# Second attention of a fused conv and attention stack on eight cores: scores formed in both orientations, no transposed probabilities

## The edit

The scores are formed twice. Once with queries on the partitions, as before (`queries(c)`), for the minima alone. And once with keys on the partitions (`keys(c)`, two products of 128 columns for each chunk of queries, in banks of their own), so that the exponentials come out in the orientation in which the last product needs them. The minima can't be a bias for each partition there, so VectorE writes them negated and rounded to fp32r (`mx2`), and TensorE accumulates them onto the scores with one fp32r product for each chunk (`over_max(c)`), in the form of L481. ScalarE's exponentials read the result without a bias, and their output `p2` is the stationary side of the last product. The transposes, `pt2`, the context products and `ctx2` are gone. The product with the folded output weight comes first instead: `xm2` = `x2` by `mo[:, L2HEAD]`, 129 columns for each chunk, in the place of two fillers, copied by VectorE in one instruction ahead of the minima. Three fillers in front of the transposes become one in front of the last products.

```diff
@@ TensorE
-            keep_clock(2, S2_BANK[0])
+            pe.wait_ge(mo_ready, 1)
+            for c in range(NCH):
+                i = pe.matmul(PS[:, XM2_BANK, (C + 1) * c:(C + 1) * c + C + 1], x2[:, P * c:P * c + P], mo[:, L2HEAD, :],
+                              start=True, stop=True)
+            i.then_inc(xm2_ready, 1)
             pe.wait_ge(q2_done, 1)
-            for c in range(NCH):
+            pe.wait_ge(tok_copied, 2)
+
+            def queries(c):
                 pe.matmul(PS[:, S2_BANK[c], 0:T], q2[:, P * c:P * c + P], x2[:, :], start=True, stop=True).then_inc(s2_ready, 1)
 
-            pe.wait_ge(tok_copied, 2)
-            keep_clock(3, PT2_BANK[0])
+            def keys(c):
+                for k in range(NCH):
+                    pe.matmul(PS[:, ST2_BANK[c], P * k:P * k + P], x2[:, P * k:P * k + P], q2[:, P * c:P * c + P], start=(k == 0), stop=False)
+
+            def over_max(c):
+                pe.wait_ge(max2_done, c + 1)
+                pe.matmul(PS[:, ST2_BANK[c], 0:T], mx2[:, c:c + 1].to_broadcast([P, P]),
+                          ident_r[:, :].unsqueeze(1).to_broadcast([P, NCH, P]), start=False, stop=True).then_inc(st2_ready, 1)
+
+            queries(0)
+            keys(0)
+            queries(1)
+            over_max(0)
+            keys(1)
+            over_max(1)
+            keep_clock(1, Q2_BANK)
+            pe.wait_ge(xm2_done, 1)
             for c in range(NCH):
                 pe.wait_ge(exp2_done, c + 1)
                 for k in range(NCH):
-                    i = pe.transpose(PS[:, PT2_BANK[c], P * k:P * k + P], p2[:, c, P * k:P * k + P], ident)
-                i.then_inc(pt2_ready, 1)
-            for c in range(NCH):
-                pe.wait_ge(pt2_copied[c], 1)
-                for k in range(NCH):
-                    i = pe.matmul(PS[:, CTX2_BANK[c], 0:P], xs[:, 0, k, :], pt2[:, k, P * c:P * c + P], start=(k == 0), stop=(k == NCH - 1))
-                i.then_inc(ctx2_ready, 1)
-            pe.wait_ge(mo_ready, 1)
-            for c in range(NCH):
-                pe.wait_ge(ctx2_copied[c], 1)
-                pe.matmul(PS[:, OUT2_BANK[c], 0:C + 1], ctx2[:, P * c:P * c + P], mo[:, L2HEAD, :], start=True, stop=True).then_inc(out2_ready, 1)
+                    i = pe.matmul(PS[:, OUT2_BANK[c], 0:C + 1], p2[:, c, k, :], xm2[:, k, :], start=(k == 0), stop=(k == NCH - 1))
+                i.then_inc(out2_ready, 1)
@@ ScalarE
             for c in range(NCH):
-                act.wait_ge(min2_done, c + 1)
-                act.activation(p2[:, c, :], PS[:, S2_BANK[c], 0:T], ACT.Exp, scale=-1.0, bias=mn2[:, c:c + 1]).then_inc(exp2_done, 1)
-
-            act.wait_ge(pt2_ready, 1)
-            act.copy(pt2[:, :, 0:P], PS[:, PT2_BANK[0], 0:T].rearrange("p (k t) -> p k t", k=NCH)).then_inc(pt2_copied[0], 1)
-            act.wait_ge(ctx2_ready, 1)
-            act.copy(ctx2[:, 0:P], PS[:, CTX2_BANK[0], 0:P]).then_inc(ctx2_copied[0], 1)
+                act.wait_ge(st2_ready, c + 1)
+                act.activation(p2[:, c, :, :].rearrange("p k t -> p (k t)"), PS[:, ST2_BANK[c], 0:T], ACT.Exp, scale=-1.0).then_inc(exp2_done, 1)
@@ VectorE
             rest_scores(0)
+            dve.wait_ge(xm2_ready, 1)
+            dve.tensor_copy(xm2[:, :, :], PS[:, XM2_BANK, 0:NCH * (C + 1)].rearrange("p (c f) -> p c f", c=NCH)).then_inc(xm2_done, 1)
 
             for c in range(NCH):
                 dve.wait_ge(s2_ready, c + 1)
-                dve.tensor_reduce(mn2[:, c:c + 1], PS[:, S2_BANK[c], 0:T], AX.X, ALU.min).then_inc(min2_done, 1)
+                dve.tensor_reduce(mx2[:, c:c + 1], PS[:, S2_BANK[c], 0:T], AX.X, ALU.min, negate=True).then_inc(max2_done, 1)
             rest_scores(1)
-            dve.wait_ge(pt2_ready, 2)
-            dve.tensor_copy(pt2[:, :, P:T], PS[:, PT2_BANK[1], 0:T].rearrange("p (k t) -> p k t", k=NCH)).then_inc(pt2_copied[1], 1)
-            dve.wait_ge(ctx2_ready, 2)
-            dve.tensor_copy(ctx2[:, P:T], PS[:, CTX2_BANK[1], 0:P]).then_inc(ctx2_copied[1], 1)
```

More of the change, by code:

```diff
@@ L141, in build @@
         a8, x2, q2 = sb("a8", [P, C]), sb("x2", [P, T]), sb("q2", [P, T])
-        mn2 = sb("mn2", [P, NCH])
-        p2, pt2 = sb("p2", [P, NCH, T]), sb("pt2", [P, NCH, T])
-        ctx2 = sb("ctx2", [P, T])
+        mx2 = sb("mx2", [P, NCH], F32R)
+        p2 = sb("p2", [P, NCH, NCH, P])
+        xm2 = sb("xm2", [P, NCH, C + 1])
         rr2 = sb("rr2", [P, NCH])
@@ L203, in build @@
         a8_ready, a8_done, a_ready, ahi_done, alo_done = sems("a8_ready a8_done a_ready ahi_done alo_done")
[L204 to L209, removed]
+        x2_done, q2_ready, q2_done, s2_ready, max2_done, st2_ready, exp2_done = sems(
+            "x2_done q2_ready q2_done s2_ready max2_done st2_ready exp2_done")
+        xm2_ready, xm2_done, out2_ready, out2_added = sems("xm2_ready xm2_done out2_ready out2_added")
         route_ready, rl_done, rexp_done, comb_done, combt_ready, combt_done, b2_ready = sems(
@@ L277, in build @@
         A8_BANK, A_BANK = 0, (2, 3)
-        XT_BANK, Q2_BANK, S2_BANK, PT2_BANK, CTX2_BANK, OUT2_BANK = (0, 5), 1, (4, 5), (6, 7), (0, 1), (4, 5)
+        XT_BANK, XM2_BANK, Q2_BANK, S2_BANK, ST2_BANK, OUT2_BANK = (0, 5), 0, 1, (4, 5), (6, 7), (4, 5)
         ROUTE_BANK, H_BANK, EO_BANK, WF_BANK = 7, (3, 4, 2, 1), (5, 6, 0), 1
```

## What the kernel has to compute

```python
t = t + _L2_attn_ref(_ln_t(t), Wq, bq, Wk, bk, Wv, bv)

def _L2_attn_ref(x, Wq, bq, Wk, bk, Wv, bv):
    q = jnp.einsum('bnd,ed->bne', x, Wq) + bq
    k = jnp.einsum('bnd,ed->bne', x, Wk) + bk
    v = jnp.einsum('bnd,ed->bne', x, Wv) + bv
    att = jax.nn.softmax(jnp.einsum('bne,bme->bnm', q, k), axis=-1)
    return jnp.einsum('bnm,bme->bne', att, v)
```

## Where the time went without the edit

| | us |
|---|---|
| median of 3 runs | 102.97 (102.85 to 102.98) |
| the profiled execution | 103.02 |
| its span on the slowest core | 100.8 |
| spans of the eight cores | 99.0 to 100.8 |
| TensorE busy (with fillers) | 95.7 |
| VectorE busy | 55.9 |
| ScalarE busy | 47.0 |
| GpSimd busy | 26.5 |

### One profiled run, no edit

One profiled execution on the slowest core, in us unless ns is written; L12 is line 12 of the kernel. 1 busy time (PEld: TensorE's weight loads), 2 busy tenths in 40 slices (PEclk: granted clock), 3 DMA queues, 4 the chain that ended last, 5 costly groups with the idle time before them and its releaser, 6 DMA issues.

```text
span 100.8 us, 1871 instructions; the slowest of 8 cores (99.0 to 100.8 us)
## 1 busy us (share of the span) xinstructions
PE 95.7 (95%) x673; PEld 83.1 (82%) x673; DVE 55.9 (55%) x189; ACT 47.0 (47%) x110; POOL 26.5 (26%) x54
## 2 busy tenths in 40 slices
PE   5998999999899999899999999999999999999990
PEld 5845899979565498777999999899999999898880
DVE  0213242405965138465748534594669798798921
ACT  3221100027354433651439365943789787751740
POOL 7561000499999996000000000005000000000000
PEclk9999999999999999999999999999999999999999
DMA  2999999940000000000000000000000000000001
GB/s 47 203 289 308 329 309 345 288 187 7 0 0 0 0 0 7 3 0 0 0 0 0 7 3 0 0 0 0 7 0 0 0 0 0 10 0 0 0 0 52
DMA packets 2058, 6.04 MB, mean 60 GB/s; under 512 B 241, under 2 KB 1026, under 8 KB 1794
## 3 DMA queue, kind: packets, MB, share of 16 engines
q1 hardware_dynamic: 1904, 5.77, 18.8%
q10 hardware_dynamic: 146, 0.16, 0.5%
HBM read 5.80 MB, written 0.13 MB: 59 GB/s over the span
## 4 chain that ended last, share of the span: by engine, by line
PE 88%; DVE 7%; issue 1%; ACT 0%; POOL 0%; DVEq 0%; POOLq 0%
PE PS L376 15%; PE PS L656 8%; PE PS L491 4%; PE PS L738 4%; PE PS L729 4%; PE PS L750 3%; PE PS L481 2%; PE PS L431 2%; PE PS L640 2%; PE PS L741 2%; PE PS L440 2%; PE PS L715 2%; PE PS L645 2%; PE PS L641 2%; PE PS L719 2%; PE PS L716 2%
## 5 line engine op out<-in xcount | busy, mean ns | idle before, releaser
L376 PE MATMUL PS<-zeros 128*128 128x128 f32 x112 | 20.4, 336 | 1.1 <-POOL zeros L311 1.1
L376 PEld LDWEIGHTS PS<-zeros 128*128 128x128 f32 x112 | 18.4, 245 | 2.3 <-issue 1.1
L656 PE MATMUL PS<-w,hT 128*128 128x128 f32 x64 | 8.4, 277 | 0.0
L366 POOL TENSOR_TENSOR xs_hi<-xs,zeros 128x256 fp32r<-128x256 f32 x1 | 0.7, 725 | 29.0 <-DVE xs L1112 29.0
L656 PEld LDWEIGHTS PS<-w,hT 128*128 128x128 f32 x64 | 7.7, 191 | 0.5 <-issue 0.5
L930 ACT ACTIVATE hT<-PS,in_b 128x256 f32<-128x256 f32 x16 | 6.6, 472 | 2.9 <-PE PS L656 2.9
L1199 DVE SCALAR_TENSOR_TENSOR tok<-PS,comb,tok 128x128 f32<-128x128 f32 x16 | 4.9, 347 | 5.3 <-PE PS L656 5.2
L956 ACT ACTIVATE p<-PS,mn 128x256 f32<-128x256 f32 x16 | 6.7, 476 | 1.1 <-DVE mn L1220 0.6
L340 POOL TENSOR_TENSOR wfold<-wraw 128x1143 f32<-128x1143 f32 x3 | 6.3, 2085 | 0.0
L867 ACT ACTIVATE p<-PS 128x1024 f32<-128x1024 f32 x4 | 4.1, 1026 | 4.2 <-PE PS L481 4.2
L359 POOL TENSOR_TENSOR w_lo<-w,w_hi 128x256 fp32r<-128x256 f32 x8 | 5.8, 730 | 0.6
(11 more groups left out here) (260 smaller groups left out, 219.9 us busy)
## 6 DMA issues: line engine op xcount, KB each, us to landing
w<-dram_w SPq DMA_DIRECT2D x2, 1024.0 KB, 14.0
wraw<-dram_wv SPq DMA_DIRECT2D x1, 576.0 KB, 6.8
woT<-dram_wo SPq DMA_DIRECT2D x1, 576.0 KB, 8.0
wraw<-dram_wq SPq DMA_DIRECT2D x1, 576.0 KB, 10.0
wraw<-dram_wk SPq DMA_DIRECT2D x1, 576.0 KB, 10.9
wf1raw<-dram_wf SPq DMA_DIRECT2D x1, 256.0 KB, 14.7
wf<-dram_wf SPq DMA_DIRECT2D x1, 256.0 KB, 14.8
in_a<-dram_a SPq DMA_DIRECT2D x1, 208.0 KB, 3.0
```

Of the source, the lines that this page charges most:

```text
L376: pe.matmul(PS[:, bank, 0:P], zeros[:, 0:P], zeros[:, 0:P], start=True, stop=True)
L656: i = pe.matmul(PS[:, bank, at:at + C], hT[:, e % 2, hc, P * c:P * c + P], w2[:, e, hc, :], start=(hc == 0), stop=(hc == HC - 1))
```

## A guess before measuring

The bound was taken to be a latency chain through the stage's second half on the slowest core. Steps leaving it, less 0.44 and 0.42 added, plus 0.07 saved, gave 1.1 us: 103.02 to 101.9, range 101.6 to 102.4 (8 in 10).

## On the chip

Faster: a run takes 0.84% less time than it did.

| | before | after |
|---|---|---|
| median | 102.91 (102.80 to 102.98, 4 runs) | 102.00 (101.91 to 102.05, 4 runs) |
| ratio, 95% interval | | 0.9916 (0.9888 to 0.9945) |
| profiled execution, its span | 103.02, 100.8 | 101.91, 99.7 |

The change makes the kernel 0.9 us faster, where 1.1 was forecast. The interval of the ratio does not reach 1.

The account below looks back on a forecast made before the run.

Parts of the forecast that it names:

- The sum of 1.1: Second half's chain in the stage: `tok` complete at 46.66 instead of 47.77, 1.1 us earlier.
- the minimum as a product: TensorE, between second minimum and second exponential: one fp32r record of 256 columns with its load, 0.42, bounds 0.28 to 0.54.
- `keys(0)` costs 0.44: TensorE, between the score products: four records of 128 columns make the second minimum end 0.44 later, 44.51 instead of 44.07.
- The exponential without biases: ScalarE, second half: exponential without a column of biases takes 0.39, bounds 0.37 and 0.46, saving 0.07.
- The fold in the fillers' place costs nothing: TensorE, before the scores: `x2` by `mo` replaces two filler matmuls, four records each; the scores' start stays at 42.47.
- The slack of VectorE's copy: VectorE, before the first minimum: copy of `xm2` ends 43.10, minimum can't start before 43.21; slack 0.11.
- The first half is no worse off: First half of the tokens: output products land about 45.6, leaving VectorE to divide and add until 46.15.
- Nothing behind takes the gain back: After the stage: everything hangs on `tok`, filler still ends first; one more issue gap would cost 0.08.
- Loads that don't overlap: `keys(0)` and second output set: 0.08 more for each record, 0.64 together, gain 0.46, time 102.5; chance 0.10.
- A hidden gain: After the stage: something later has its own date, or filler or a load ends last; time 102.97; chance 0.05.
- third rival: TensorE with fewer fillers falls to half pace in the dense stages behind; 5 us of it gives 104.4; chance 0.05.

Follow-up runs that it names:

- the doubled products: Changed kernel with the two products of `keys(0)` formed a second time into an unread bank, ahead of `queries(1)`: 102.46 us, ratio 0.9937 against the kernel before.
- the order with queries first: Changed kernel with `queries(1)` moved ahead of `keys(0)` in TensorE's order: 101.88 us, ratio 0.9893 against the kernel before.

## Looking back

### Why the prediction was right

Forecast 101.9, measured 102.0, in the range. Term by term, from the start of the score products (42.47 before, 42.42 after):

| | predicted | measured after |
|---|---|---|
| scores to start of second minimum | 1.61 | 1.61 |
| second minimum's end | 2.04 | 2.03 |
| second exponential's start | 2.46 | 2.52 |
| the exponential | 0.39 | 0.38 |
| from its end to the reciprocal | 0.78 | 0.80 |
| reciprocal's start to sum's end | 0.56 | 0.56 |
| end of `tok` | 4.19 | 4.26 |

- **The sum of 1.1 came out as 1.04.** The mis-sized term is the minimum as a product. I took 0.42, measured from the start of the load in the earlier trace rows, and laid it against the end of the minimum. From the load's start it is 0.43, as predicted; but the load starts 0.06 after the minimum's end (44.45 to 44.51), and that hop was not in the term. The way from the exponential's end to the reciprocal adds 0.02. The prediction's text has 0.54 for reciprocal and sum, its times (46.10 to 46.66) have 0.56, which is what was measured.
- **`keys(0)` costs 0.44**: right, and on the path, by the doubled products (0.44 more in the stage) and by the order with queries first.
- **The exponential without biases**: right, 0.38 for 0.39. The Trainium skill, "ScalarE: Activation LUTs", section "What ACT_TABLE_LOAD costs", would have given 0.40; the row is 0.02 below it.
- **The fold in the fillers' place costs nothing**: right (0.45 for four records in both). The slack of VectorE's copy was 0.21, not 0.11, since the copy starts at 42.53, before the end of `a_lo` at 42.61.
- **The first half is no worse off**: right, its products land at 45.60, its sum ends at 46.16.
- **Nothing behind takes the gain back**: right, 53.0 from the stage's end to the end in both kernels, the two issue gaps of 0.24 in the same places.
- **The rivals.** Loads that don't overlap: refuted by the eight loads of L627 in 1.04 and by the doubled products. A hidden gain: refuted by the equal rest. The clock: it didn't fall with this change, but the third rival's mechanism exists in this kernel. Without the fillers behind the stage it costs 1.0 us, without all of them 2.7. The argument against the rival, that the stage is denser in records, isn't shown to be the reason. By the same count the changed kernel without its two fillers inside has 30 records in 4.5 us, still denser than the kernel before with 34 in 5.6, and its clock fell on ten of 80 cores, which the kernel before never showed. No row of the prediction showed where the edge lies, so that the change stayed on its right side is in part luck.
- **The time.** 0.9 between medians and 1.04 in the stage are compatible (the interval reaches from 0.6 to 1.15 us). The two profiled executions differ by 1.11: 1.04 in the stage, 0.05 by its start on the slowest core and the rest behind it. What makes the medians differ by less isn't shown; the start varies from run to run (the kernel before ranged from 102.16 to 103.68 in 19 executions on one chip) and is the likely place.

One reading of the prediction was off without harm. It laid the new exponential against 0.46, which is half of what the two with biases take together. They overlap, and one of them takes 0.48, so an exponential became shorter by 0.09 and not 0.07; the times of the sum don't hang on it:

```profile
L909 ACT ACTIVATE p<-PS,mn x2: 476/476/477, 43.7 to 44.1; 128x256 f32<-128x256 f32 x2
```

### What to carry to other kernels

In a chain of short dependent steps, count for each rewriting the steps that leave the chain and those that enter it. Multiplying by the folded weight first took a product and a copy off the chain and put nothing there (0.89 us); forming scores twice swapped two steps for two (0.18 us, in the stage only). Take a step's price from end to start, with the hop between engines in it, and order TensorE's products so that the input of another engine comes first. Fillers that look idle can hold the clock: before thinning them out, look at how long TensorE would then stand idle, and afterwards at the granted clock of every core in every execution, as one clean profile proves little.

### What the runs showed of the hardware

- The granted clock's row isn't the whole story early in the kernel. Filler records take 0.23 at 17.75 us with a granted clock of 1.00, against 0.11 later. The moment of the change differs from core to core: in the changed kernel VectorE starts `xn`, the normalised input of the first attention, at 18.53 on core 0 and 18.54 on core 3, but the last of the products that select the heads (L438) starts at 24.45 on core 0 and 22.71 on core 3. Of these 1.74 us only 0.66 are left where the stage starts (40.93 and 40.27): just ahead of it VectorE's pieces L1098 and L1104 take 1.02 and 1.25 on core 3 and 0.50 and 0.34 on core 0. In both kernels' profiled executions the slowest core is one of the late kind. What sets the moment, and what lengthens the two pieces, wasn't tried.
- The same idle stretch of 1.8 us behind the stage took the clock down on six cores and not on two, in one execution. With the two fillers inside the stage gone instead, it fell on one to three cores in six executions of ten.
- Two VectorE copies out of PSUM with no wait between them start 0.33 apart at 0.42 each.
